# One decoder kernel for 16 images: the row inverse of five images in two single-rate parts, and new job orders

## The chip, the cores and the metric

The kernel runs on the 8 cores of one Trainium2 chip, each with its five engines: TensorE (PE in the rows, its weight loads PEld), VectorE (DVE), ScalarE (ACT), GpSimd (POOL) and SyncE (SP). The metric is the device time of the slowest core in microseconds, and the profile is that of the slowest core of one execution.

## The reference

Sixteen images of 256x256 go through three stages. First a three-level Haar transform whose detail bands are weighted by a softmax over dot products of the coefficients with weight maps, and whose coarsest band is weighted by a sigmoid, followed by the inverse transform:

```python
for (h, v, d), (Wd, bd) in zip(reversed(details), det_params):
    flat = jnp.stack([h, v, d], axis=1).reshape(B, -1)
    w = jax.nn.softmax(flat @ Wd + bd, axis=-1)
    rec = _idwt2(rec, h * w[:, 0, None, None], v * w[:, 1, None, None], d * w[:, 2, None, None])
```

Then layer norm, causal attention with 16 heads over the 256 rows of each image, and a residual sum. Then layer norm and a gated recurrence that steps over the images, and a last residual sum:

```python
ft = jax.nn.sigmoid(xt @ wf.T + c @ uf.T + bf)
it = jax.nn.sigmoid(xt @ wi.T + c @ ui.T + bi)
gt = jnp.tanh(xt @ wc.T + c @ uc.T + bc)
c = ft * c + it * gt
...
h = jnp.tanh(jnp.einsum('tbi,oi->tbo', x, wo) + c_final @ uo.T + bo)
```

Everything is float32.

## The kernel before

Every core computes the keys and values of all 16 images, but only 32 of each image's 256 rows (its own rows) as queries, as inputs of the recurrence and as output. An image lies as two tiles of 128 rows by 256 columns side by side, 512 columns in all.

The jobs of one image, by the names in the order of TensorE's program: **Y** is the row transform (one fp32 product of 512 columns, line 1504), fed by the Haar steps along each row (`haar`, lines 356 and 358), which VectorE makes for image 0 and GpSimd for the others. ScalarE copies Y from PSUM into `yh`. VectorE forms ten **dot products** of an image with the weight maps (`image_dots`, line 1006, into `dot_junk`); for groups of two or three images it sums them (`tok_sums`, TensorE's **SUM**, line 1536), and after ScalarE's exponential it makes the band scales `band_s` (`tok_weights`). The four column bands of `yh` are then scaled in place, by ScalarE for images 0 to 3 and by GpSimd for the others (`scale_bands`, line 406). **Z** is the row inverse (one fp32 product of `row_inv` with the scaled `yh`, line 1555). An fp32 product appears as two records in the trace.

From Z, ScalarE takes the variance (line 632), GpSimd the deviation (`reciprocal_std`, lines 417 and 419), and ScalarE writes the normalised copy `xs` (line 641). **TX** transposes it (line 1563); ScalarE rounds it to the single-rate type into `xt_hi` and VectorE makes the remainder `xt_lo` (line 1155), so that **K** and **V** are made of single-rate products of 256 columns (line 1488), with weights that are split in the same way (`wh_hi`, `wh_lo`). The three weight foldings **WH** are fp32 products. **Q** serves a pair of images, **S** are the scores, VectorE takes row maxima (line 1136), ScalarE exponentials and normalises, **T0** and **T1** transpose, **PV** (pairs) and **WO** (groups of four or two images) end the attention. SyncE gathers each image's own rows by DMA from `xs` into `own`; GpSimd's `reciprocal_std` of image n waits for the gather of image n - 2. GpSimd brings the own rows back through the column inverse (`own_features`, an outer and an inner half). **TX2**, **FI**, **G** and **X** are the recurrence's input products of a group, **SCAN** its products for images 0 to 10, **PUT_X** and **STATE** those for 11 to 15, **CU** the last. **WARM** are products that nothing uses.

Each engine works strictly through its own list of jobs, which is written out by hand: `PE_PROGRAM` for TensorE and lists of calls for the others. Semaphores tie them together. The staged results go through five PSUM banks in the order of TensorE's program.

Of the kernel before, what the change touches and what calls it, by code (L numbers as in the profile page):

```python
# [58 lines left out]
SCALED_ON_ACT = range(4)  # L59
FINAL_ON_DVE, FINAL_ON_POOL = (1, 3, 4), (0, 2)  # L60
# [27 lines left out]
def back_group(image):  # L88
# [25 lines left out]
    ("STATE", 13), ("G", 4), ("PUT_X", 14), ("STATE", 14), ("PUT_X", 15), ("STATE", 15), ("X", 4), ("WARM", 2),  # L114
    ("CU", 0),
# [24 lines left out]
def build(nc, x, maps, first_consts, second_consts, late_consts, qkv, ffn, rest, out):  # L140
    ctx = ExitStack()
    with ctx:
# [26 lines left out]
        ones = sb("ones", [P, P])  # L169

# [37 lines left out]
        act_spare = sb("act_spare", [P, TILES])  # L208

        var = sb("var", [P, 2, TILES])  # L210
        square_junk = sb("square_junk", [P, 2, TILES, D])
# [19 lines left out]
        xo = sb("xo", [P, len(BACK_GROUPS), D])  # L231
# [13 lines left out]
        c_wide = sb("c_wide", [P, KT, P // OWN, OWN])  # L245
# [18 lines left out]
        wh_hi_done = sem("wh_hi_done")  # L264
        u_high_done, u_left_done, u_mid_done, u_split = (sem(k) for k in (
# [47 lines left out]
        raw_map = map_raw[:, :, :, :].rearrange("p j i c -> p (j i) c")  # L313

# [85 lines left out]
        def _(pool):  # L400
            def scale_bands(n):

                at = n % YH_RING
                pool.wait_ge(tok_done, tok_group(n) + 1)
                for b, (first, end) in enumerate(BANDS):
                    last = pool.tensor_scalar(yh[:, at, :, first:end], yh[:, at, :, first:end], band_s[:, n, b:b + 1], None,  # L406
                                              ALU.mult)
                last.then_inc(scaled, 1)
# [73 lines left out]

            pool.wait_ge(dve_set, 1)
            map_low()
            haar(pool, "pool", 1)
            haar(pool, "pool", 2)
            haar(pool, "pool", 3)
            haar(pool, "pool", 4)
            haar(pool, "pool", 5)
            reciprocal_std(0)  # L490
            reciprocal_std(1)
            haar(pool, "pool", 6)
            keep_std(0)
            keep_std(1)
            scale_bands(4)
            reciprocal_std(2)
            haar(pool, "pool", 7)
            keep_std(2)
            haar(pool, "pool", 8)
            reciprocal_std(3)  # L500
            reciprocal_std(4)
            keep_std(3)
            haar(pool, "pool", 9)
            haar(pool, "pool", 10)
            haar(pool, "pool", 11)
            scale_bands(5)
            scale_bands(6)
            keep_std(4)
            reciprocal_std(5)
            own_features(0, OUTER)  # L510
            reciprocal_std(6)
            keep_std(5)
            haar(pool, "pool", 12)
            scale_bands(7)
            keep_std(6)
            haar(pool, "pool", 13)
            reciprocal_std(7)
            scale_bands(8)
            keep_std(7)
            scale_bands(9)  # L520
            reciprocal_std(8)
            own_features(0, INNER)
            haar(pool, "pool", 14)
            reciprocal_std2(0)
            reciprocal_std(9)
            scale_bands(10)
            haar(pool, "pool", 15)
# [3 lines left out]
            own_features(1, OUTER)  # L531
            own_features(1, INNER)
            keep_std(9)
            keep_std(10)
            scale_bands(12)
            reciprocal_std(11)
            reciprocal_std2(1)
            keep_std(11)
            reciprocal_std(12)
            own_features(2, OUTER)  # L540
            scale_bands(13)
            reciprocal_std(13)
            scale_bands(14)
            keep_std(12)
            reciprocal_std(14)
            keep_std(13)
            keep_std(14)
            scale_bands(15)
            own_features(2, INNER)
            reciprocal_std(15)  # L550
            own_features(3, OUTER)
            reciprocal_std2(2)
            keep_std(15)
            own_features(3, INNER)
            own_features(4, OUTER)
            reciprocal_std2(3)
            own_features(4, INNER)
# [4 lines left out]
        def _(act):  # L562
# [62 lines left out]
            def variances(n):  # L625

                full(act, "Z", n)
                if n >= 2:

                    act.wait_ge(std_ready, n - 1)  # L630
                for i in range(TILES):
                    last = act.activation(square_junk[:, n % 2, i, :], bank("Z", n)[:, i * D:(i + 1) * D], ACT.Square,  # L632
                                          scale=D ** -0.5, accum_out=var[:, n % 2, i:i + 1])
                last.then_inc(var_ready, 1)
# [96 lines left out]
            take_x(0)  # L731
            split_wh(2)
            take_xt_hi(0)
            take_y(5)
            variances(1)
            take_x(1)
            take_k(0)
# [1140 lines left out]
```

## Time and profile before

| | us |
|---|---|
| Three timed runs | 223.53, 224.0, 225.11; median 224.0 |
| The profiled execution | 224.42 |
| Its span on the slowest core (core 1) | 222.7 |
| Spans of the eight cores | 218.9 to 222.7 |
| TensorE busy | 197.5 (89%) |
| VectorE busy | 167.6 (75%) |
| ScalarE busy | 150.6 (68%) |
| GpSimd busy | 116.7 (52%) |

The rows count microseconds from the start of the span. A busy share is an average over stretches with different limits, so the stretches are read one by one. The ends of matmuls are modelled and overlap, so that the spacing of their starts, or the chain of waits, tells what a product costs in a row of others. Of TensorE's granted clock, 1.00 is the upper level (2.4 GHz) and 0.50 the lower (1.2 GHz).

### The profile page before, as it was taken

The page shows a single profiled execution, that of the slowest core. Times are in us where ns is not written, and L with a number is a line of the kernel's source. Part 1 is how long each engine was busy: PE and PEld are TensorE (multiplying, and loading weights), DVE is VectorE, ACT ScalarE, POOL GpSimd, SP SyncE. Part 2 cuts the span into 40 slices and gives each one's busy share as a digit, 9 for nine tenths or more (in the row PEclk, how much of TensorE's full clock was granted, in tenths as well). Part 3 has the DMA queues.
Part 4 walks back from the last instruction along what each step waited for, and adds up shares of the span by engine and source line. Part 5 has one row for each costly group of instructions (what it writes and reads, how often), then busy time and mean ns, then how long its engine had stood idle before and what let it go on. Part 6 is the DMA issues. An engine that isn't in the chain of part 4 may idle for free.

```text
span 222.7 us, 7856 instructions; the slowest of 8 cores (218.9 to 222.7 us)
## 1 busy us (share of the span) xinstructions
PE 197.5 (89%) x2890; PEld 163.9 (74%) x2890; DVE 167.6 (75%) x864; ACT 150.6 (68%) x484; POOL 116.7 (52%) x265
## 2 busy tenths in 40 slices
PE   8386296799998999989999999999999999999870
PEld 8273273685675876868888878798879889899760
DVE  1389996797878989968899888876756668775354
ACT  2051148769879999779977987897969998411112
POOL 0199602789599849997139771366355610310003
PEclk9999769999969999999999999999999999999996
DMA  5999960000000000000000000000000000000003
GB/s 98 303 302 369 339 238 1 4 15 9 0 9 1 9 0 10 7 9 4 0 3 10 3 13 9 5 3 0 9 15 1 10 3 6 0 3 3 6 1 94
DMA packets 3957, 10.72 MB, mean 48 GB/s; under 512 B 848, under 2 KB 1872, under 8 KB 3664
## 3 DMA queue, kind: packets, MB, share of 16 engines
q1 hardware_dynamic: 3776, 9.97, 13.8%
q8 instruction: 23, 0.38, 0.7%
q10 hardware_dynamic: 144, 0.26, 0.6%
q14 instruction: 14, 0.11, 0.2%
HBM read 9.18 MB, written 0.52 MB: 44 GB/s over the span
## 4 chain that ended last, share of the span: by engine, by line
PE 67%; DVE 10%; ACT 9%; POOL 7%; DMA 3%; issue 3%; DVEq 0%; POOLq 0%
PE stage L1488 28%; PE stage L1555 5%; PE scores L1654 5%; PE scores L1629 4%; PE stage L1663 4%; DVE dot_junk L1006 4%; PE stage L1504 3%; DMA xin<-x_in_d 3%; PE small L1590 2%; PE stage L1563 2%; POOL yh L406 2%; PE small L1488 2%; PE stage L1681 2%; POOL rstd L419 2%; PE small L1591 2%
## 5 line engine op out<-in xcount | busy, mean ns | idle before, releaser
L1006 DVE CUSTOM_DVE_ANT_1 dot_junk<-yh,wmap 128x128 f32<-128x128 f32 (+1 forms) x144 | 45.6, 375 | 1.2 <-ACT yh L590 0.8
L406 POOL TENSOR_SCALAR yh<-yh,band_s 128x64 f32<-128x64 f32 (+2 forms) x48 | 33.2, 708 | 7.0 <-DVE y_mean L1086 7.0
L650 ACT ACTIVATE probs<-scores,neg_max 128x128 f32<-128x128 f32 x64 | 26.8, 443 | 0.4 <-DVE neg_max L1136 0.2
L1136 DVE CUSTOM_DVE_ANT_0 scores<-scores,const 128x128 f32<-128x128 f32 x64 | 21.3, 384 | 6.8 <-PE scores L1654 6.7
L658 ACT ACTIVATE probs<-probs,row_inv_sum 128x128 f32<-128x128 f32 (+1 forms) x60 | 24.3, 483 | 1.5 <-DVE row_inv_sum L1142 1.5
L417 POOL TENSOR_SCALAR var<-var 128x2 f32<-128x2 f32 x16 | 4.2, 263 | 39.6 <-ACT square_junk L632 35.1
L1488 PE MATMUL stage<-xt_hi,wh_hi 128*128 128x256 f32 x64 | 20.5, 321 | 1.1 <-DVE xt_lo L1155 1.1
L1504 PE MATMUL stage<-y,const 128*128 128x512 f32 x32 | 16.6, 605 | 3.6 <-DVE y L358 3.6
L1488 PE MATMUL stage<-wh_hi,xt_hi 128*128 128x256 f32 x64 | 19.5, 305 | 0.0
L1488 PE MATMUL stage<-xt_lo,wh_hi 128*128 128x256 f32 x64 | 18.5, 289 | 0.0
L1488 PE MATMUL stage<-xt_hi,wh_lo 128*128 128x256 f32 x64 | 18.4, 287 | 0.0
L1488 PE MATMUL stage<-wh_hi,xt_lo 128*128 128x256 f32 x64 | 17.9, 280 | 0.0
L1488 PE MATMUL stage<-wh_lo,xt_hi 128*128 128x256 f32 x64 | 17.9, 279 | 0.0
L1555 PE MATMUL stage<-yh,const 128*128 128x512 f32 x32 | 17.0, 612 | 0.7 <-POOL yh L406 0.7
L641 ACT ACTIVATE xs<-stage,rstd 128x256 f32<-128x256 f32 x32 | 13.6, 485 | 5.3 <-POOL rstd L419 5.1
L623 ACT COPY probs_t<-stage 128x384 f32<-128x384 f32 x32 | 15.1, 492 | 2.3 <-PE stage L1663 2.3
L590 ACT COPY yh<-stage 128x512 f32<-128x512 f32 x16 | 9.7, 606 | 10.2 <-PE stage L1504 10.2
L1663 PE MATMUL stage<-const,probs 128*128 128x128 f32 x96 | 15.4, 286 | 0.0
L1590 PE MATMUL small<-c_parts,u_parts 128*128 128x64 bf16 x132 | 15.3, 190 | 0.0
L1591 PE MATMUL small<-c_parts,u_parts 128*128 128x64 bf16 x132 | 15.2, 190 | 0.0
L472 POOL TENSOR_TENSOR ln<-ln,neg_half 128x1 f32<-128x1 f32 x5 | 3.1, 614 | 23.0 <-DVE ln L1173 23.0
L1592 PE MATMUL small<-c_parts,u_parts 128*128 128x32 bf16 x132 | 15.1, 178 | 0.0
(174 smaller groups left out, 685.9 us busy)
## 6 DMA issues: line engine op xcount, KB each, us to landing
xin<-x_in_d SPq DMA_DIRECT2D x7, 512.0 KB, 18.9
w_rest<-rest_in_d SPq DMA_DIRECT2D x1, 1280.0 KB, 18.3
w_ffn<-ffn_in_d SPq DMA_DIRECT2D x1, 1024.0 KB, 23.4
map_raw<-maps_in_d SPq DMA_DIRECT2D x1, 768.0 KB, 9.2
qkv_raw<-qkv_in_d SPq DMA_DIRECT2D x1, 768.0 KB, 14.2
own<-xs SPq DMA_DIRECT2D x32, 16.1 KB, 1.8
xin<-x_in_d SPq DMA_DIRECT2D x2, 256.0 KB, 8.3
const<-second_in_d SPq DMA_DIRECT2D x1, 448.0 KB, 10.7
```

The lines of the kernel that those rows point to most:

```text
L406: last = pool.tensor_scalar(yh[:, at, :, first:end], yh[:, at, :, first:end], band_s[:, n, b:b + 1], None, ALU.mult)
L623: act.copy(probs_t[:, 2 * (n % 2) + m], bank(f"T{m}", n)[:, 0:SC_W]).then_inc(free_sem(f"T{m}", n), 1)
L650: act.activation(probs[:, n % 2, m, first:end], scores[:, m, first:end], ACT.Exp, scale=-1.0, bias=neg_max[:, j:j + 1], accum_out=row_sum[ ...
L658: act.activation(probs[:, n % 2, m, first:end], probs[:, n % 2, m, first:end], ACT.Copy, scale=row_inv_sum[:, j:j + 1]).then_inc(probs_rea ...
L1006: dve.tensor_tensor_reduce(junk, yh[:, at, :, first:end], weights, 1.0, 0.0, ALU.mult, ALU.add, level_dots[:, n, 0:1] if col == 9 else dot ...
L1136: last = dve.tensor_tensor_reduce(at, at, causal[:, first:end], 1.0, HIGHEST, ALU.add, ALU.min, neg_max[:, 2 * m + part:2 * m + part + 1])
L1488: last = pe.matmul(dst, lhs, rhs, start=(n == 0), stop=(n == len(terms) - 1))
L1504: pe.matmul(bank("Y", n), row_fwd, y[:, n % Y_RING].rearrange("p i c -> p (i c)"), start=True, stop=True)\
L1555: pe.matmul(bank("Z", n), row_inv, yh[:, at].rearrange("p i c -> p (i c)"), start=True, stop=True)\
L1590: pe.matmul(both, u_parts[:, 0, w, k, cols], two, start=(k == 0), stop=False)
L1591: pe.matmul(both, u_parts[:, 1, w, k, cols], two, start=False, stop=False)
L1663: last = pe.transpose(bank(f"T{m}", n)[:, cols], probs[:, n % 2, m, cols], ident)
```

## The change

Three things change.

Z of images 11 to 15 becomes two products of the single-rate type that add up in PSUM. GpSimd's scaling writes its result rounded into `yz_hi` (two slots) and leaves `yh` as it is; VectorE's new `split_z` multiplies `yh` by the scale again and subtracts the rounded part into `yz_lo` (one slot). ScalarE copies `row_inv` once to the single-rate type. The scaling of image n + 2 waits for Z n, the split of image n + 1 too.

GpSimd gets a `hold(n)`, which waits until the dots of the first n images are made and then writes a spare tile: one ahead of image 3's Haar steps, one later.

The lists of all four engines are written anew. The normalisation of image 15 on VectorE counts on a semaphore of its own, and some buffers now share memory (`xo` with `map_raw`, `c_wide` with `map_half`, one `square_junk` instead of two).

```diff
+TWO_PART_Z = range(11, IMAGES)
...
-    ("Y", 2), ("Y", 3), ("SUM", 0), ("WH", 1), ("WH", 2), ("Y", 4), ("Z", 0), ("WARM", 3), ("Y", 5), ("TX", 0),
+    ("Y", 2), ("SUM", 0), ("WH", 1), ("Y", 3), ("Y", 4), ("Z", 0), ("Z", 1), ("WH", 2), ("TX", 0), ("Y", 5),
...
+        row_inv_r = sb("row_inv_r", [P, P], F32R)
+        yz_hi, yz_lo = sb("yz_hi", [P, 2, TILES, D], F32R), sb("yz_lo", [P, TILES, D], F32R)
...
+        def z_high(n):
+            return yz_hi[:, n % 2]
...
                 pool.wait_ge(tok_done, tok_group(n) + 1)
+                if n - 2 in TWO_PART_Z:
+                    full(pool, "Z", n - 2)
+                dst = z_high(n) if n in TWO_PART_Z else yh[:, at]
                 for b, (first, end) in enumerate(BANDS):
-                    last = pool.tensor_scalar(yh[:, at, :, first:end], yh[:, at, :, first:end], band_s[:, n, b:b + 1], None,
+                    last = pool.tensor_scalar(dst[:, :, first:end], yh[:, at, :, first:end], band_s[:, n, b:b + 1], None,
                                               ALU.mult)
...
+            def hold(n):
+                pool.wait_ge(dots_done, DOTS * n)
+                pool.memset(pool_spare[:, :], 0.0)
...
+            def copy_row_inv():
+                act.wait_ge(const_in, 16)
+                act.copy(row_inv_r[:, :], row_inv).then_inc(row_inv_set, 1)
...
+            def split_z(n):
+
+                at = n % YH_RING
+                dve.wait_ge(scaled, n + 1 - len(SCALED_ON_ACT))
+                if n - 1 in TWO_PART_Z:
+                    full(dve, "Z", n - 1)
+                for b, (first, end) in enumerate(BANDS):
+                    last = dve.scalar_tensor_tensor(out=yz_lo[:, :, first:end], in0=yh[:, at, :, first:end],
+                                                    scalar=band_s[:, n, b:b + 1], in1=z_high(n)[:, :, first:end].bitcast(F32),
+                                                    op0=ALU.mult, op1=ALU.subtract)
+                last.then_inc(z_low_done, 1)
...
-                pe.matmul(bank("Z", n), row_inv, yh[:, at].rearrange("p i c -> p (i c)"), start=True, stop=True)\
-                    .then_inc(full_sem("Z", n), 1)
+                if n in TWO_PART_Z:
+                    pe.wait_ge(row_inv_set, 1)
+                    pe.wait_ge(z_low_done, n + 1 - TWO_PART_Z.start)
+                    pe.matmul(bank("Z", n), row_inv_r[:, :], z_high(n).rearrange("p i c -> p (i c)"), start=True, stop=False)
+                    pe.matmul(bank("Z", n), row_inv_r[:, :], yz_lo[:, :, :].rearrange("p i c -> p (i c)"), start=False, stop=True)\
+                        .then_inc(full_sem("Z", n), 1)
...
```

Of the lists, three places are shown as they stand in the program. The first is GpSimd's at the start, before the change, where image 2's Haar steps end and image 3's begin:

```order
L356 TENSOR_TENSOR y<-haar_lo 128x2x32 [waits haar_step]
L358 TENSOR_TENSOR y<-haar_lo 128x2x32
L356 TENSOR_TENSOR haar_lo<-xin 128x256 [waits haar_step,x_loaded1]
L358 TENSOR_TENSOR y<-xin 128x2x128
L356 TENSOR_TENSOR haar_lo<-haar_lo 128x128 [waits haar_step]
```

And after it, at the same place (line numbers have moved):

```order
L363 TENSOR_TENSOR y<-haar_lo 128x2x32 [waits haar_step]
L365 TENSOR_TENSOR y<-haar_lo 128x2x32
L495 MEMSET pool_spare 128x2 [waits dots_done]
L363 TENSOR_TENSOR haar_lo<-xin 128x256 [waits haar_step,x_loaded1]
L365 TENSOR_TENSOR y<-xin 128x2x128
```

The hold stands between the two images; all that GpSimd does later is behind it.

The second is TensorE's start, before the change, from the first weight folding (`qkv_raw`) to TX 0 (`xs`); `y` is Y, `yh` Z, `level_dots` SUM, `ones` WARM:

```order
L1488 MATMUL stage<-qkv_raw,const 128x256 x4
L1504 MATMUL stage<-y,const 128x512 x2
L1536 MATMUL stage<-level_dots,ones 128x24
L1488 MATMUL stage<-qkv_raw,const 128x256 x8
L1504 MATMUL stage<-y,const 128x512
L1555 MATMUL stage<-yh,const 128x512
L1484 MATMUL small<-ones 128x128 x3
L1504 MATMUL stage<-y,const 128x512
L1563 MATMUL stage<-const,xs 128x128 x4
```

After it:

```order
L1526 MATMUL stage<-qkv_raw,const 128x256 x4
L1542 MATMUL stage<-y,const 128x512
L1574 MATMUL stage<-level_dots,ones 128x24
L1526 MATMUL stage<-qkv_raw,const 128x256 x4
L1542 MATMUL stage<-y,const 128x512 x2
L1600 MATMUL stage<-yh,const 128x512 x2
L1526 MATMUL stage<-qkv_raw,const 128x256 x4
L1608 MATMUL stage<-const,xs 128x128 x4
```

SUM 0 now comes ahead of image 3's Y, and the third folding stands behind Z 0 and Z 1.

The third is VectorE's list at the first split. Before the change, `xt_lo` of image 9 and what follows it, a reciprocal of row sums, a copy of means and the gate inputs:

```order
L1155 TENSOR_TENSOR xt_lo<-stage,xt_hi 128x512 [waits xt_hi_ready]
L1142 RECIPROCAL row_inv_sum<-row_sum 128x2 [waits exp_done]
L1093 COPY means<-stage 128x6 [waits stage_full2]
L1202 TENSOR_TENSOR pre<-small,x_gate 128x192 [waits stage_free1,stage_full1,small_full]
L1204 TENSOR_TENSOR pre<-pre,small 128x192 [waits pre_step]
```

After it, from the same `xt_lo` on:

```order
L1176 TENSOR_TENSOR xt_lo<-stage,xt_hi 128x512 [waits xt_hi_ready]
L1203 SCALAR_TENSOR_TENSOR yz_lo<-yh,band_s,yz_hi 128x2x128 [waits scaled]
L1203 SCALAR_TENSOR_TENSOR yz_lo<-yh,band_s,yz_hi 128x2x64
L1203 SCALAR_TENSOR_TENSOR yz_lo<-yh,band_s,yz_hi 128x2x32 x2
L1157 ISA scores,neg_max<-scores,const 128x128 [waits s_full,late_const_in]
L1157 ISA neg_max 128x1
```

The split of image 11 stands directly behind image 9's `xt_lo`, with a row maximum of S behind it.

## Rows read from the trace of the kernel before

**Rows 1.** Stretches of the span: length, busy time and instructions per engine, granted clock, DMA.

```profile
core 1: us, PE busy (x) PEld busy (x) DVE busy (x) ACT busy (x) POOL busy (x), PEclk, DMA share, GB/s
16.00:40.00 24.00, 15.21 (x52) 10.10 (x51) 21.47 (x119) 10.30 (x29) 11.12 (x25) 0.86 0.65 230
60.00:97.00 37.00, 34.84 (x432) 26.66 (x433) 33.41 (x176) 32.96 (x107) 33.03 (x70) 0.95 0.02 6
97.00:188.00 91.00, 91.00 (x1558) 78.23 (x1557) 68.78 (x370) 78.84 (x268) 46.51 (x113) 1.00 0.02 6
198.00:216.00 18.00, 16.75 (x411) 15.90 (x407) 8.93 (x43) 2.62 (x7) 0.73 (x2) 1.00 0.01 3
```

**Rows 2.** Who waited for whom: total us, times, longest.

```profile
PE stage L1536 <- DVE level_dots L1054: 4.0, 1, 4.0
...
POOL var L417 <- DMA own<-xs: 4.4, 2, 3.7
```

**Rows 3.** VectorE in time: start, length; dots of images 0, 1 and of 3.

```profile
15.12 0.44 DVE L1006 CUSTOM_DVE_ANT_1 dot_junk<-yh,wmap 128x256 f32<-128x256 f32 x1 [0.23 <-DVE wmap L987]
...
17.48 0.37 DVE L1006 CUSTOM_DVE_ANT_1 dot_junk<-yh,wmap 128x128 f32<-128x128 f32 x1
...
24.10 0.62 DVE L1006 CUSTOM_DVE_ANT_0 dot_junk<-yh,wmap_a 128x64 f32<-128x64 f32 x1
...
31.47 0.42 DVE L1006 CUSTOM_DVE_ANT_1 dot_junk<-yh,wmap 128x256 f32<-128x256 f32 x1
...
32.95 0.29 DVE L1006 CUSTOM_DVE_ANT_1 dot_junk<-yh,wmap 128x128 f32<-128x128 f32 x1
...
33.80 0.22 DVE L1006 CUSTOM_DVE_ANT_0 dot_junk<-yh,wmap_a 128x64 f32<-128x64 f32 x1
```

**Rows 4.** GpSimd in time: Haar steps, a scaling, own features.

```profile
17.67 0.66 POOL L356 TENSOR_TENSOR haar_lo<-xin 128x256 f32<-128x256 f32 x1
...
25.57 0.29 POOL L358 TENSOR_TENSOR y<-haar_lo 128x64 f32<-128x64 f32 x1
...
92.05 3.36 POOL L406 TENSOR_SCALAR yh<-yh,band_s 128x256 f32<-128x256 f32 x4
...
100.29 0.48 POOL L467 TENSOR_SCALAR h<-h,own 128x256 f32<-128x256 f32 x1
```

**Rows 5.** Short stretches: length, TensorE's busy time, granted clock, DMA.

```profile
16.00:22.20 6.20, 3.71 (x13) 1.00 1.00 365
22.20:26.20 4.00, 0.01 (x2) 0.79 0.95 331
26.20:32.60 6.40, 6.40 (x19) 0.60 0.85 297
62.00:66.00 4.00, 4.00 (x20) 0.57 0.03 8
```

**Rows 6.** The chain that ended last, in time: start, us, what.

```profile
26.19 0.59 PE stage L1536 x2
26.78 5.86 PE stage L1488 x16
...
34.40 0.85 ACT square_junk L632 x4
...
35.83 0.85 POOL rstd L419
...
37.69 0.64 PE stage L1563 x4
...
54.39 1.42 PE stage L1488 x12
...
127.78 0.86 PE stage L1555 x2
...
166.08 0.86 PE stage L1555 x2
```

**Rows 7.** Groups of VectorE instructions by line: count, busy us, mean ns.

```profile
L1231 DVE SCALAR_TENSOR_TENSOR gate<-gate,c 128x64 f32<-128x64 f32 x16 | 3.8, 239 | 7.7 <-ACT gate L711 6.0 <-ACT gate L707 1.5
...
L1180 DVE SCALAR_TENSOR_TENSOR u_left<-w_rest,u_parts 128x512 f32<-128x512 f32 x3 | 2.1, 684 | 0.0
```

More of the change, by code:

```diff
@@ L486, in _ @@
             haar(pool, "pool", 2)
+            hold(2)
             haar(pool, "pool", 3)
@@ L735, in _ @@
             variances(1)
             take_x(1)
+            take_y(5)
+            tok_exps(1)
             take_k(0)
-            tok_exps(1)
-            split_u_high(1)
-            take_xt_hi(1)
-            scale_bands(2)
-            take_v(0)
-            take_y(6)
-            variances(2)
-            take_k(1)
+            take_xt_hi(1)
+            take_y(6)
+            split_u_high(0)
+            take_v(0)
+            scale_bands(2)
+            scale_bands(3)
+            take_k(1)
@@ L759, in _ @@
-            normalise(0, 0)
             normalise(0, 1)
-            take_x(4)
-            tok_exps(2)
-            exps(1, 0)
-            exps(1, 1)
-            take_k(3)
-            take_y(8)
-            take_probs_t(0, 0)
-            take_probs_t(0, 1)
+            take_probs_t(0, 0)
+            variances(4)
+            exps(1, 0)
+            tok_exps(2)
+            exps(1, 1)
+            take_probs_t(0, 1)
+            take_k(3)
+            take_y(9)
+            take_x(4)
             normalise(1, 0)
+            take_v(3)
@@ L799, in _ @@
+            take_y(11)
+            exps(3, 1)
+            take_y(12)
+            take_x(6)
+            take_k(5)
+            normalise(3, 0)
+            split_u_mid(0)
+            take_probs_t(2, 1)
+            take_v(5)
             normalise(3, 1)
-            take_probs_t(2, 1)
             take_probs_t(3, 0)
+            take_xt_hi(6)
+            take_y(13)
             take_probs_t(3, 1)
-            take_xt_hi(6)
+            variances(7)
             exps(4, 0)
-            variances(7)
@@ L806, in _ @@
-            take_y(12)
+            exps(4, 1)
+            normalise(4, 0)
             take_x(7)
-            exps(4, 1)
+            split_u_high(2)
+            split_u_mid(1)
+            normalise(4, 1)
+            split_u_mid(2)
+            take_xt_hi(7)
+            take_v(6)
             take_k(6)
-            normalise(4, 0)
-            take_xt_hi(7)
-            split_u_mid(2)
+            take_y(14)
+            exps(5, 0)
             variances(8)
-            take_v(6)
-            exps(5, 0)
+            exps(5, 1)
@@ L853, in _ @@
+            take_k(9)
+            gate_tanh(1)
+            normalise(7, 1)
+            take_v(9)
+            take_probs_t(7, 1)
+            take_xt_hi(10)
+            variances(11)
+            take_x(11)
             exps(8, 0)
+            exps(8, 1)
+            normalise(8, 0)
             gate_tanh(2)
-            take_probs_t(6, 1)
-            exps(8, 1)
-            take_xt_hi(10)
-            take_probs_t(7, 0)
-            take_v(9)
-            variances(11)
-            take_probs_t(7, 1)
@@ L862, in _ @@
             take_k(10)
-            normalise(8, 0)
-            take_x(11)
+            take_xt_hi(11)
+            variances(12)
+            take_v(10)
             normalise(8, 1)
+            take_x(12)
+            tok_exps(5)
+            take_probs_t(8, 0)
+            apply_ln2(1)
             exps(9, 0)
-            take_v(10)
-            take_xt_hi(11)
-            take_y(15)
-            apply_ln2(1)
+            take_k(11)
+            exps(9, 1)
             normalise(9, 0)
-            take_k(11)
@@ L1361, in _ @@
+            invert_sums(5, 1)
+            take_means(3)
+            image_dots(13, 0)
+            split_u_low(1)
+            row_maxima(6, 0)
+            split_u_low(2)
             row_maxima(6, 1)
-            tok_sums(4)
-            take_logits(4)
+            tok_weights(4)
+            invert_sums(6, 0)
             take_xt_lo(8)
-            invert_sums(6, 0)
-            image_dots(13, 0)
+            image_dots(13, 1)
+            image_dots(14, 0)
+            take_means(4)
+            invert_sums(6, 1)
@@ L1403, in _ @@
+            split_z(12)
+            next_state(2)
+            take_xt_lo(11)
+            invert_sums(8, 1)
+            add_attention(1)
+            row_maxima(9, 0)
+            take_scan(3)
+            row_maxima(9, 1)
+            take_queries(5)
+            invert_sums(9, 0)
+            keep_x(0)
             invert_sums(9, 1)
-            take_logits(5)
+            tok_weights(5)
             row_maxima(10, 0)
-            tok_weights(5)
+            take_xt_lo(12)
             next_state(3)
+            split_z(13)
@@ L1554, in job_z @@
                     pe.wait_ge(scaled, n + 1 - len(SCALED_ON_ACT))
-                pe.matmul(bank("Z", n), row_inv, yh[:, at].rearrange("p i c -> p (i c)"), start=True, stop=True)\
-                    .then_inc(full_sem("Z", n), 1)
+                if n in TWO_PART_Z:
[4 more added lines that the diff above has]
+                        .then_inc(full_sem("Z", n), 1)
+                else:
+                    pe.matmul(bank("Z", n), row_inv, yh[:, at].rearrange("p i c -> p (i c)"), start=True, stop=True)\
+                        .then_inc(full_sem("Z", n), 1)
             def job_tx(n):
```

453 lines of the change are left out of this document (213 added, 240 removed), and 38 rows, old and new, of the table PE_PROGRAM.

## The prediction

> **What bounds the kernel now.** The profiled execution took 224.42 us, 222.7 of them its span; the three timed runs have a median of 224.0, so 0.42 comes off at the end. I read the table by stretches first [rows 1]. From 97 to 188 us TensorE is busy 91.00 of 91.00 us at the full granted clock, while VectorE has 68.78, ScalarE 78.84 and GpSimd 46.51: there only less TensorE work, or an earlier begin, moves the end. Between 60 and 97 TensorE has 34.84 of 37 and the other three 33 each: everything is nearly full, so a lead can be kept but hardly made. From 16 to 40 TensorE has 15.21 of 24, at a mean clock of 0.86. That is the loose stretch.
>
> The list of waits, next, names the largest hole in it: TensorE stood 4.0 us for the last step of the first token sums on VectorE [rows 2]. VectorE's timeline shows why that came so late. The 20 dot products of images 0 and 1 ran from 15.12 to 24.72, while the ten of image 3 took 2.55 (31.47 to 34.02): 9.6 were paid for what image 3's pace makes 5.1 [rows 3]. Beside them GpSimd made the Haar steps of images 3, 4 and 5, from 17.67 to 25.86 [rows 4]; beside image 3's dots it stood idle. In the hole the granted clock fell (0.79 over 22.2 to 26.2, 0.60 over 26.2 to 32.6 [rows 5]), and the two weight foldings behind it took 5.86 on the chain of waits [rows 6]. They are eight fp32 products of 256 columns, half a row transform's 512 each, which takes 0.86: 3.4 at the full clock, so 2.4 went to the clock.
>
> **The change part by part.** *The hold at the start.* GpSimd now waits for these 20 dots before it begins image 3. At 17.48 five were done. The fifteen left are, at image 3's pace, its last five (32.95 to 34.02, 1.07) and a whole image (2.55): done at 21.1, a gain of 3.6. The token sums after them ran beside GpSimd before and do so again, at the same price, and SUM 0 begins at 22.6 instead of 26.2 [rows 6]. What does the hold delay? Its own queue: images 3 to 6 now run from 21.1, at 2.73 each (8.19 for three [rows 4]), until 32.0, and the first deviation (variance to reciprocal root) stands behind them. Its variance would be there at about 30.5. On TensorE the Y products of images 3 and 4 wait for GpSimd until 24 and 27, which leaves gaps; on ScalarE image 0's normalised copy stands behind the copy of the third folding. Followed along both queues, TX 0 begins at 34 instead of 37.7, with Z 1 done where Y 5 was, the same size: 3.7 earlier. If the clock falls again in the gaps, the three foldings ahead of it cost up to 2.4 more, which leaves 1.3. I take 3.0, nearer to the full clock, since TensorE's stop ahead of SUM 0 shrinks to 1.4 and the 2.5 idle between 16 and 22.2 left the clock at 1.00 [rows 5].
>
> Here the Trainium skill speaks. By "GPSIMD Engine Reference", section Specifications, GpSimd shares its SBUF interfaces with VectorE and contends with VectorE instructions that have two SBUF inputs. The dots have, and the rows above agree. But the new split of Z's input has them too, so by that rule it is slowed in its turn: at the dots' ratio, 9.6 to 5.1, five splits would take 11.5 us of VectorE where I reckon 6 below, still within the idle time named there.
>
> *The two-part products.* Each of Z 11 to Z 15 is now one fp32 product of 512 columns, 0.86 on the chain, the first at 127.78 and the last at 166.08, all in the full stretch. K is 12 single-rate products of 256 columns in 1.42, 0.118 each [rows 6]; two of 512 are 0.47. Saved: 0.39 each, 1.95 in all, on the bounding engine. The other end is nothing, if such a product ran no faster than fp32; K's columns speak against it, and more than 0.39 is not in the column count. *VectorE's low part* is four operations, for 256, 128, 64 and 64 columns. The nearest rows, of the same operation, are 684 ns for 512 columns and 239 for 64 [rows 7]; on the line through them the four are 430 + 303 + 239 + 239, 1.2 us, between 0.7 (as one operation) and 2.3 (at the dots' ratio). Five are 6 us; VectorE is idle 22 between 97 and 188 [rows 1], and that covers them. *GpSimd's rounded part* replaces the scaling in place with the same four operations, 3.36 where a row shows them [rows 4]; a write dearer by 1 us each falls into 44 idle us. *ScalarE* makes one more copy, of the row inverse, within 12 idle us.
>
> *The waits that this adds.* Z n now waits for GpSimd and then VectorE. Behind the split on VectorE stand row maxima and state steps, and behind those ScalarE's exponentials and TensorE's S. At Z 12 it is tightest, since GpSimd scales image 12 only after Z 11's deviation: variance to deviation 2.3 (34.40 to 36.68 [rows 6]), scaling 3.36, split 1.2, together 6.9. TensorE has K 10 and V 10 in between, 2.84, and PV 3, SCAN 2, SUM 5, TX 11, S 9 and one T, by the chain's pieces about 4 more: 6.8. Z 13 to 15 have more. I cost these waits at nothing; where that cover fails is the second rival.
>
> *The new order between 40 and 97.* Before it scales image 8, GpSimd now also does image 14's Haar steps (2.7) and the inner half of group 0's own features (three operations of up to 0.48, 1.4 [rows 4]). TensorE's extra work ahead of Z 8 is Y 13, Y 14 and WO 0, three times 0.86, 2.6. GpSimd falls behind by 1.5, where it had 4.0 idle of 37. The bounds are 0 and 4.1; I take 1.0. The second hold waits for dots long made and costs its memset. *The end.* Gate products of the last group move ahead of the last state products; TensorE is idle 1.25 of the 18 us from 198 [rows 1], so between nothing and 1.2; I take 0.3.
>
> Sum: 224.42 - 3.0 - 1.95 + 1.0 - 0.3 = 220.2, and with the 0.42 off, 219.8: I predict that.
>
> **The rivals.** *The lead is lost.* GpSimd's extra work costs its full 4.1 and the clock falls early, leaving 1.3: 224.0 - 1.3 - 1.95 + 4.1 - 0.3 = 224.6; with one of the two, 222.9 or 221.5. For it: 33 of 37 us busy on three engines at once. Against: all three begin their backlog earlier too. I put it at 222.8. That the products miss the single rate belongs here as well: 221.8.
>
> *VectorE's queue waits for GpSimd at the splits.* GpSimd can stand 3.7 for a gather at the deviation [rows 2], which now stands directly ahead of scalings. Then 2.3 + 3.7 + 3.36 + 1.2 is 10.6 against the 6.8 of cover, and all that is queued behind the split is late by 3.8. This decides from the point where a split ends more than 6.8 after the Z before it; at two or three of the five images, 8 to 11 us come on top: 228 to 231, slower. For it: both queues are strict. Against: GpSimd is busy half of that stretch, and of two such waits only one was long.
>
> *More comes back.* Between 62 and 66 the clock was at 0.57 [rows 5], which is 1.7 us of products. If that stretch keeps the full clock, the early one too (0.7 more) and GpSimd loses nothing (1.0), it is 219.8 - 3.4 = 216.4.
>
> **How the numbers follow.** Chances: forecast 0.54 (its own range 217.8 to 221.8), more comes back 0.15, lead lost 0.19, VectorE's queue 0.12. The range may leave out 0.2: its lower end, 215.8, takes in the case of more, its upper, 224.9, the worst sum of the lost lead with a little for the timing; beyond it lies VectorE's queue. A difference under 1%, 2.24 us, can hardly be told from none by a measurement of this kernel, so the bounds are 221.8 and 226.2. Faster are the first two cases but for the forecast's edge, 0.66; within 1% most of the lost lead and that edge, 0.22; slower the queue, 0.12.
>
> **What would show it.** Right: the dots of images 0 and 1 end near 21 and SUM 0 begins near 22.6; TX 0 begins near 34; Z 11 to 15 take about 0.47 on the chain; TensorE is still full from about 95 on. Wrong: dots no faster behind the hold, so that GpSimd was not what slowed them; a clock below 1.00 for long between 22 and 34; TensorE idle ahead of Z 8 for GpSimd; S or T products that wait for ScalarE after each split.

## The result: slower by about 1%

The changed kernel took 226.89 us (median of six runs, 226.29 to 228.66) where the kernel before took 224.14 beside it: a ratio of 1.014, 95% interval 1.008 to 1.020. A second set of twelve runs, made later, gave 1.006 (1.002 to 1.010). Forecast were 219.8 us and a range up to 224.9.

Ratios here and below leave out the executions in which one die ran longer at a lower clock, the medians in us do not, and the profiled execution (227.19 us) is itself one whose second die did (median 224.1 us at 0.959, against 220.8 at 0.973), so I read core 3 of the first die, with cores 6 and 7 beside it. The spans and mean granted clocks of three of the eight cores:

```profile
core 3: 220.3 us, clock 0.981
...
core 6: 224.7 us, clock 0.952
core 7: 225.5 us, clock 0.958
```

The five left out lie between 220.5 and 223.4. Before, the eight were 218.9 to 222.7. Some cores are still within that, and the time is that of the slowest.

**The start.** VectorE's dots of image 1 in time (core 3), its first and its last:

```profile
18.20 0.43 DVE L1027 CUSTOM_DVE_ANT_1 dot_junk<-yh,wmap 128x256 f32<-128x256 f32 x1
...
21.11 0.08 DVE L1027 DVE_READ_ACCUMULATOR2_ANT level_dots<- 128x1 f32 x1
```

Behind the hold ten dots take 2.99, and the dots end at 21.2 where 24.72 stood before [rows 3]. The first token sums begin at 23.37, where the chain had 26.19 [rows 6]. But the first transposes, TX 0, on core 3 of the changed kernel and then on core 0 of the kernel before:

```profile
34.19 0.63 PE L1608 MATMUL stage<-const,xs 128*128 128x128 f32 x4 [1.51 <-ACT xs L657]
```

```profile
34.64 0.63 PE L1563 MATMUL stage<-const,xs 128*128 128x128 f32 x4 [1.51 <-ACT xs L641]
```

The 37.69 of [rows 6] is core 1, the latest of the eight. Over all cores TX 0 began at 34.6 to 37.7 before (median 35.5), and begins at 33.4 to 36.0 now (median 34.7). The first token sums moved by 2.2 in the median (25.2 to 23.0), TX 0 by 0.8. Three later kernels with the same start (`a_again`, `a_fill`, `a_haar15`) have TX 0 at medians of 33.9 to 35.2, which would make it 0.3 to 1.6.

**The middle.** Two stretches of [rows 1] (length, busy time and instructions of PE, PEld, DVE, ACT, POOL, clock, DMA), on core 3 of the kernel before and then on core 3 of the changed one:

```profile
60.00:97.00 37.00, 35.49 (x446) 26.75 (x445) 32.28 (x169) 33.45 (x110) 34.27 (x70) 1.00 0.02 6
97.00:188.00 91.00, 90.74 (x1592) 77.83 (x1591) 71.14 (x378) 78.32 (x265) 45.59 (x111) 1.00 0.02 6
```

```profile
60.00:97.00 37.00, 33.37 (x428) 24.68 (x427) 33.07 (x179) 32.50 (x108) 35.98 (x77) 1.00 0.02 6
97.00:188.00 91.00, 89.28 (x1589) 79.03 (x1588) 74.47 (x376) 78.68 (x271) 44.85 (x109) 1.00 0.02 6
```

From 60 to 97 GpSimd is busy 35.98 of 37, where this core had 34.27, and TensorE has lost 2.1 us of work (35.49 to 33.37). From 97 on TensorE stands 1.7 of the 91 us, where it stood 0.3. TensorE's waits from 60 to 110 on this core, and those of the kernel before on the same core:

```profile
PE stage L1542 <- POOL y L365: 1.8, 1, 1.8
PE stage L1583 <- ACT xs L657: 1.7, 1, 1.7
PE stage L1526 <- issue: 1.0, 1, 1.0
PE stage L1608 <- ACT xs L657: 0.7, 1, 0.7
```

```profile
PE scores L1654 <- ACT probs L650: 0.6, 1, 0.6
PE stage L1555 <- POOL yh L406: 0.5, 1, 0.5
PE small L1488 <- ACT xt_hi L665: 0.3, 1, 0.3
```

5.2 us of holes stand where 1.4 stood. The three large ones are Y 13 at 83.7 (it waits for image 13's Haar steps), WO 0 at 89.7 (directly behind the attention product whose result it needs) and MEAN 3 at 102.8. The first two stand on all eight cores. The hole of 1.7 at MEAN 3 stands on five (0, 2, 3, 6 and 7); on cores 1 and 4 it is split between SUM 4, a few jobs earlier, and MEAN 3, and on core 5 only 0.7 is left. Core 4's two:

```profile
PE stage L1574 <- issue: 0.8, 1, 0.8
...
PE stage L1583 <- ACT xs L657: 0.7, 1, 0.7
```

The hole at MEAN 3 on core 3 in the chain of waits:

```profile
97.06 0.57 POOL haar_lo L363
...
100.01 0.57 POOL ln L482
...
100.86 0.22 POOL var L427
...
101.14 0.72 POOL rstd L429
101.89 0.85 ACT xs L657 x2
...
102.78 0.39 PE stage L1583 x2
```

MEAN 3 takes the PSUM bank that Z 8 had, five staged jobs earlier. The bank is free when ScalarE has written image 8's normalised copy; that copy needs image 8's deviation, and in GpSimd's list the deviation stands behind image 15's Haar steps, which Y 15 takes only more than 15 us later.

**The clock.** Core 6, the stretch behind that hole, and the 16 products of FI 0, directly behind image 8's transposes, on core 3 and then on core 6:

```profile
100.00:110.00 10.00, 8.28 (x72) 6.99 (x72) 7.88 (x43) 6.98 (x23) 2.21 (x7) 0.70 0.02 5
```

```profile
105.49 1.79 PE stage L1526 x16
```

```profile
107.53 3.41 PE stage L1526 x16
```

Four cores (0, 2, 6, 7), all with the hole of 1.7, have a clock of 0.70 to 0.83 between 100 and 110; from TX 8 to TX 9 they take 11.9 to 13.3, the other four 11.2. On core 5 the clock was 0.83 between 80 and 90, behind the hole at Y 13. Earlier the change gained clock: between 60 and 66 six of the eight cores had 0.72 to 0.84 before, and all eight have 1.00 now.

**The products.** The two parts and the splits, grouped by form (count, busy us, mean ns of one):

```profile
L1596 PE MATMUL stage<-yz_hi,row_inv_r 128*128 128x512 f32 x5 | 2.4, 482 | 0.0
L1597 PE MATMUL stage<-yz_lo,row_inv_r 128*128 128x512 f32 x5 | 2.0, 392 | 0.0
...
L1203 DVE SCALAR_TENSOR_TENSOR yz_lo<-yh,band_s,yz_hi 128x256 fp32r<-128x256 f32 x5 | 2.7, 543 | 0.5 <-PE stage L1597 0.3 <-POOL yz_hi L416 0.2
L1203 DVE SCALAR_TENSOR_TENSOR yz_lo<-yh,band_s,yz_hi 128x64 fp32r<-128x64 f32 x10 | 2.4, 277 | 0.0
L1203 DVE SCALAR_TENSOR_TENSOR yz_lo<-yh,band_s,yz_hi 128x128 fp32r<-128x128 f32 x5 | 2.0, 399 | 0.0
```

A split is 1.4 by the busy time of these rows. In the chain the products follow each other faster, 0.47 a pair:

```profile
125.91 0.24 PE stage L1596
126.15 0.23 PE stage L1597
```

### The profile page after: what moved, and what is told of

It is laid out like the page before. It is cut to its first block, busy times and chain, and to the rows that moved or that the text cites. A ratio compares the mean times of both kernels' runs of the same rounds, so it can differ in the third digit from the quotient of the medians.

```text
span 225.5 us, 7891 instructions; the slowest of 8 cores (220.3 to 225.5 us)
## 1 busy us (share of the span) xinstructions
PE 200.2 (89%) x2890; PEld 165.5 (73%) x2890; DVE 173.3 (77%) x884; ACT 150.4 (67%) x485; POOL 115.4 (51%) x267
## 4 chain that ended last, share of the span: by engine, by line
PE 57%; POOL 19%; DMA 7%; ACT 6%; DVE 3%; issue 3%; SPq 2%; DVEq 0%; POOLq 0%
PE stage L1526 25%; POOL yh L416 7%; DMA qkv_raw<-qkv_in_d 6%; PE scores L1699 4%; PE scores L1674 4%; PE stage L1711 4%; POOL y L365 3%; POOL haar_lo L363 3%; PE small L1635 2%; POOL rstd L429 2%; PE stage L1608 2%; PE stage L1729 2%; PE stage L1600 2%; PE small L1636 2%; ACT yh L625 2%
## 5 line engine op out<-in xcount | busy, mean ns | idle before, releaser
L1027 DVE CUSTOM_DVE_ANT_1 dot_junk<-yh,wmap 128x128 f32<-128x128 f32 (+1 forms) x144 | 44.1, 364 | 0.6 <-issue 0.4
L1526 PE MATMUL stage<-xt_hi,wh_hi 128*128 128x256 f32 x64 | 19.6, 307 | 0.1
L639 ACT COPY probs_t<-stage 128x384 f32<-128x384 f32 x32 | 15.7, 498 | 5.1 <-PE stage L1711 5.1
L416 POOL TENSOR_SCALAR yh<-yh,band_s 128x64 f32<-128x64 f32 (+2 forms) x28 | 18.9, 692 | 0.0
L1711 PE MATMUL stage<-const,probs 128*128 128x128 f32 x96 | 16.4, 286 | 0.0
L1526 PE MATMUL stage<-xt,w_ffn 128*128 128x128 f32 (+1 forms) x120 | 16.1, 290 | 0.0
L1526 PEld LDWEIGHTS stage<-xt,w_ffn 128*128 128x128 f32 x120 | 15.4, 206 | 0.5 <-issue 0.4
L1699 PE MATMUL scores<-k_t,q_diag 32*32 32x256 f32 (+1 forms) x512 | 14.7, 339 | 0.6 <-ACT probs L666 0.5
```

The lines of the kernel that those rows point to most:

```text
L416: last = pool.tensor_scalar(dst[:, :, first:end], yh[:, at, :, first:end], band_s[:, n, b:b + 1], None, ALU.mult)
L639: act.copy(probs_t[:, 2 * (n % 2) + m], bank(f"T{m}", n)[:, 0:SC_W]).then_inc(free_sem(f"T{m}", n), 1)
L1027: dve.tensor_tensor_reduce(junk, yh[:, at, :, first:end], weights, 1.0, 0.0, ALU.mult, ALU.add, level_dots[:, n, 0:1] if col == 9 else dot ...
L1526: last = pe.matmul(dst, lhs, rhs, start=(n == 0), stop=(n == len(terms) - 1))
L1699: last = pe.matmul(scores[32 * c:32 * c + 32, half, first:end], q_diag[rows, c, i, :], k_t[rows, (first_image + image) % K_RING, m, 0:end ...
L1711: last = pe.transpose(bank(f"T{m}", n)[:, cols], probs[:, n % 2, m, cols], ident)
```

## The experiments

Fifteen kernels, each timed beside the kernel before. Theory **Q**: the new orders lost the time, through GpSimd's queue. **S**: the splits and their waits. **H**: the hold, by keeping GpSimd standing. **C**: the granted clock falls behind holes, and the cores on which it does set the time.

**The three parts apart.** `a_fp32_z`: no image in two parts.

```diff
-TWO_PART_Z = range(11, IMAGES)
+TWO_PART_Z = range(0)
-            split_z(11)
...
-            split_z(15)
```

> The changed kernel with Z 11 to 15 as one fp32 product again, scaled in place by GpSimd and not split by VectorE; orders and holds stay as changed. If GpSimd's queue between 54 and 103 us is what lost the time (theory Q), the five products were a true gain of 0.39 us each, and this kernel is slower than the changed one by 1.5 to 2.0: about 228.6 us, at least 3.5 above the kernel before. If the splits and the waits behind them cost the time (theory S), it is faster than the changed one: 225 or less.

Measured: 227.83, ratio 1.014 (1.010 to 1.018). That is against S, but no firmer by the time alone: the changed kernel itself was measured at 1.014 and at 1.006. The traces are firmer: from TX 10 to TX 15, which takes in the five products, the median core takes 45.9 here and 44.2 in the changed kernel. With two parts the stretch is 1.7 shorter, close to the 1.95 of the products, and the list of TensorE's waits from 110 to 200 is empty on core 3 of the changed kernel.

`a_no_hold`:

```diff
-            hold(2)
             haar(pool, "pool", 3)
```

> The changed kernel without the first hold: GpSimd begins image 3's Haar steps at about 17 us again and does not stand 5.1 us for the dots of images 0 and 1. If that standing is what GpSimd lacks later (theory H), its queue is early again at 54 us and this kernel is faster than the changed one by 2 to 4: 223 to 225 us. If it is the order of the queue behind it (theory Q), the dots are slow again (SUM 0 near 26), the early lead of 2.4 is gone, and nothing of the later loss comes back: within 1% of the changed kernel, 225 to 229 us.

Measured: 229.36, 1.019 (1.014 to 1.023). TX 0 began at 36.5 to 38.6, median 37.7: 3.0 later than with the hold. H falls. In these orders the hold is worth having; the new orders alone would start later than the old ones.

`b_hold`, the kernel before with the hold:

```diff
             haar(pool, "pool", 2)
+            hold(2)
             haar(pool, "pool", 3)
```

> The kernel before with the first hold alone, in its own orders. There GpSimd stood 8.1 us for the first variance, from 24 to 32, so that the hold is covered. Theory Q: SUM 0 at 23 to 24 instead of 26.2, and of that lead of 2.4 some 1 to 2.4 reach the end: 221.7 to 223.2 us. Theory H: GpSimd is late by the hold for the rest, and the time is 224 us or more.

Measured: 223.59, 0.993 (0.991 to 0.996), a gain of 1.5, in Q's sense but above its times. SUM 0 hardly moved (median 25.0): there Y 3 stands ahead of it and needs image 3's Haar steps, now behind the hold. TX 0 moved by 0.3 in the median, so where the rest of the 1.5 comes from stays open. Part of it may be the clock between 60 and 70, which fell on three cores of the profiled execution here and on six before.

`b_hold_two_z` adds the two-part products to that:

```diff
-... ("Z", 13), ("K", 12), ("MEAN", 5), ("S", 11), ...
+... ("K", 12), ("MEAN", 5), ("S", 11), ("Z", 13), ...
-... ("Z", 14), ("SCAN", 5), ("K", 13), ...
+... ("SCAN", 5), ("K", 13), ("Z", 14), ...
...
             row_maxima(8, 1)
+            split_z(11)
             next_state(2)
...
             take_scan(3)
+            split_z(12)
...
             take_xt_lo(12)
+            split_z(13)
...
             take_xt_lo(13)
+            split_z(14)
...
+            split_z(15)
             take_xt_lo(14)
```

> The kernel before in its own orders with the first hold and the two-part products of Z 11 to 15: the splits stand in VectorE's queue where the scalings are done, Z 13 and Z 14 stand behind the key products that came after them, and ScalarE's squares of images 13 and 14 with them. Theory Q (the new orders alone lost the time, hold and products are gains): 1.5 for the hold and 1.95 for the products less than 1 for waits at Z 13 and 14, so 220 to 222.5 us. Theory S (the splits cost it): 224 us or more.

Measured: 226.57, 1.009 (1.006 to 1.012). Q's number missed. TensorE's largest waits from 115 to 200 (core 2), none of which the kernel with the hold alone has:

```profile
PE stage L1612 <- ACT xs L661: 1.3, 2, 0.8
PE stage L1530 <- DVE xt_lo L1180: 0.9, 2, 0.5
PE stage L1600 <- DVE yz_lo L1207: 0.4, 1, 0.4
```

These are 2.6 us for the splits and what stands behind them. From TX 10 to TX 15 the median core takes 47.6, where the kernel with the hold alone takes 44.9: 2.7 more although the products give 1.95, so that the splits and the moved products cost some 4.6 there, of which the waits shown are 2.6 and the rest isn't placed. VectorE itself stood once for GpSimd at a split, for 1.9 (core 2). S is right in these orders and not in the changed ones: the two-part products pay only with an order that leaves room for the splits.

**The place.** `a_rs8` moves the deviation of image 8:

```diff
             scale_bands(9)
+            reciprocal_std(8)
             haar(pool, "pool", 15)
             keep_std(7)
             reciprocal_std2(0)
-            reciprocal_std(8)
```

> The changed kernel with one step of GpSimd's queue moved: the deviation of image 8 stands ahead of image 15's Haar steps, the deviation of image 7's kept copy and the first own features' deviation, and not behind them. Theory Q: the hole of 1.7 us near 102 closes to under 0.5, the clock stays at 1.00 behind it on all cores, and the slowest core gains 2 to 4 us: 223 to 225 us. Theory H (the hold) and theory S (the splits): within 1% of the changed kernel.

Measured: 228.33, 1.018 (1.013 to 1.023). The hole doubled, and it stands on all eight cores. Rows of GpSimd, ScalarE and TensorE in time (core 3):

```profile
97.31 0.47 POOL L427 TENSOR_SCALAR var<-var 128x2 f32<-128x2 f32 x1 [1.33 <-ACT square_junk L648]
...
101.18 0.55 POOL L482 TENSOR_TENSOR ln<-ln,neg_half 128x1 f32<-128x1 f32 x1
...
102.04 0.60 ACT L700 ACTIVATE xn<-h,ln 128x256 f32<-128x256 f32 x1 [3.15 <-POOL ln L484]
102.55 0.82 ACT L657 ACTIVATE xs<-stage,rstd 128x256 f32<-128x256 f32 x2
...
103.42 0.59 PE L1583 MATMUL stage<-y_mean,const 128*128 128x4 f32 x2 [3.42 <-ACT xs L657]
```

The deviation came early, at 97.31, and ScalarE could not use it: ahead of image 8's copy it stands 3.15 for the deviation of the own features (line 482), and that I had left behind the Haar steps, at 101.18 where it was at 100.01. Two queues held the bank, not one. `a_haar15` moves the Haar steps instead:

```diff
             scale_bands(9)
-            haar(pool, "pool", 15)
             keep_std(7)
             reciprocal_std2(0)
             reciprocal_std(8)
+            haar(pool, "pool", 15)
```

> The changed kernel with image 15's Haar steps alone moved behind the deviation of image 8 in GpSimd's queue, so that also the own features' deviation, for which ScalarE stands ahead of image 8's normalised copy, no longer waits 2.5 us for them. Theory Q+C (the hole near 102 us comes from this one place, and the clock's fall behind it is what the slow cores lose): the hole of 1.7 closes to under 0.3, no granted clock below 1.00 between 100 and 110 on any core, the slowest core at 222.5 to 224.5 us, against 225.2 with the hole filled by work. Rival (another wait takes the place, as with the deviation of image 8 moved alone): 226 us or more.

Measured: 223.0, 0.9945 (0.991 to 0.998): one call moved by three places, and the kernel beats the one before. The same part of the chain:

```profile
100.34 0.50 ACT xn L700
100.83 0.74 ACT xs L657 x2
...
101.62 0.39 PE stage L1583 x2
```

At MEAN 3 no wait is left on this core, and 0.2 at most on the others; no core is below 1.00 between 100 and 110, and all eight spans are 217.9 to 221.1. Q is shown for this place, and the falls went with the hole, as C has it.

**The clock by itself.** `a_again` is the changed kernel once more.

> The changed kernel as it is, beside the next three kernels, for comparison with them: 225.5 to 228.5 us, 1.0 to 1.8% above the kernel before. Expected on every core by theory Q: a hole of 1.5 to 1.8 us on TensorE near 102 us, ahead of the means of token group 3, and on some cores, not on all, a granted clock below 1.00 in the 10 us behind it.

Measured: 227.13, 1.006 (1.002 to 1.010). The expectation of the hole on every core missed: the hole of 1.7 stands on three cores (1, 3 and 4; spans 223.5, 225.4 and 223.6), and these three have a clock of 0.66 to 0.83 between 100 and 110. On cores 2, 6 and 7 the clock fell earlier, to 0.74 to 0.84 between 80 and 90 behind the hole at Y 13, and at most 0.8 is left at MEAN 3; on cores 0 and 5 the hole is split into 0.8 and 0.7, and the clock stayed at 1.00. `a_fill` puts work into the hole:

```diff
             def job_v(n):
-                for i in range(TILES):
+                for i in (*range(TILES), *range(TILES if n == 7 else 0)):
```

> The changed kernel with the value product of image 7 done twice (the second time over the first, with the same result): 12 more products of 0.12 us, 1.4 us of TensorE work, directly ahead of the hole of 1.7 us near 102. GpSimd's queue and every wait stay. Theory C (it is the granted clock that falls on some cores behind this hole, and these cores set the time): the falls between 100 and 110 go, the cores that would have had them are 1.5 to 3 us faster, and the slowest core is at 223.5 to 225.5 us although more work is done. Rival (only the wait counts, the clock is chance): the same time as the changed kernel or up to 0.5 us more.

Measured: 225.19, 1.002 (0.999 to 1.004): by the ratios 1.0 us less than `a_again` beside it for 1.4 us more work, though the two intervals overlap. The trace is plainer: on all eight cores the clock is 1.00 from 30 us to the last ten, and TX 8 to TX 9 takes 11.2 on each. C holds for this hole. Four kernels keep it as it was (the changed one, `a_again`, `a_fp32_z`, `a_no_hold`): 18 of their 32 cores have the hole of 1.7, and the clock fell on 13 of these; the other 14 have no wait over 0.8 there, and it fell on none. With 3.4 (`a_rs8`) it fell on 8 of 8; with no hole (`a_haar15`) or a filled one (`a_fill`), on 0 of 16. The length alone doesn't decide, though: a hole of 1.7 to 2.0 at Y 13 stands on all 56 cores of these seven kernels, and the clock fell behind it on 9. What else decides stays open.

**The rest of the stretch.** `a_haar_early` gives the Haar steps to GpSimd's idle times between 33 and 54:

```diff
             reciprocal_std(0)
+            haar(pool, "pool", 7)
             reciprocal_std(1)
+            haar(pool, "pool", 8)
             keep_std(0)
-            haar(pool, "pool", 7)
+            haar(pool, "pool", 9)
+            haar(pool, "pool", 10)
             reciprocal_std(2)
             keep_std(1)
-            haar(pool, "pool", 8)
+            haar(pool, "pool", 11)
             reciprocal_std(3)
...
```

> The changed kernel with one edit in GpSimd's queue: the Haar steps of images 7 to 12 and 14 stand some places earlier, so that they run in the 13 us in which GpSimd stood for variances between 33 and 54 us, and not between 54 and 103, ahead of the deviations and scalings that TensorE waits for. Theory Q: GpSimd no longer bounds 54 to 103, TensorE is full from 95 to 98 us on, and the early lead and the product gain stay: 220 to 223 us. Theories S (the splits) and H (the hold): no change, 225.5 to 228 us.

Measured: 229.23, 1.018 (1.014 to 1.022). The stretch from 34 to 60 in this kernel, and in the changed one (core 3):

```profile
34.00:60.00 26.00, 20.76 (x173) 15.80 (x172) 24.67 (x136) 16.70 (x53) 17.89 (x41) 0.93 0.01 4
```

```profile
34.00:60.00 26.00, 23.95 (x203) 18.07 (x204) 23.20 (x145) 20.02 (x65) 13.55 (x34) 1.00 0.02 5
```

GpSimd was busy 4.3 us longer, VectorE was busier and got less done (136 instructions for 145), and TensorE lost 3.2. In this stretch 48 dots took VectorE 16.14 us, where 47 took 12.26: GpSimd's idle time is where the dots run faster. This agrees with the Trainium skill, "GPSIMD Engine Reference", section Specifications: GpSimd contends with VectorE instructions that have two SBUF inputs. Of TensorE's new waits in the stretch on this core, 1.6 at the token sums and 1.5 at an `xt_lo` are for VectorE; the wait at S for ScalarE grew from 0.6 to 2.0.

`a_mend` is `a_haar15` with the other two holes closed on TensorE's side:

```diff
-... ("T1", 2), ("Y", 13), ("TX", 6), ("T0", 3), ("S", 4), ("T1", 3), ("Z", 7), ("PV", 1), ("WO", 0), ("K", 6), ...
+... ("T1", 2), ("TX", 6), ("T0", 3), ("S", 4), ("T1", 3), ("Z", 7), ("Y", 13), ("PV", 1), ("K", 6), ("WO", 0), ...
...
-            take_y(13)
             take_probs_t(3, 1)
             variances(7)
+            take_y(13)
```

> The same, and on TensorE Y 13 behind Z 7 (with ScalarE's copy of it behind the squares of image 7) and WO 0 behind K 6, where it stood directly behind the attention product whose result it needs. Theory Q+C: the holes of 1.8 and 1.0 us near 84 and 90 close too, so TensorE is full from about 80 on; 2 us less than with Haar 15 alone: 220.5 to 222.5 us. Rival (these two holes are only the last of the waits there, and GpSimd's queue stays behind them): within 0.8 us of Haar 15 alone.

Measured: 225.73, 1.0075 (1.004 to 1.011). TensorE ran ahead and met one hole of 2.9 on every core (core 3):

```profile
94.95 0.39 PE L1526 MATMUL stage<-wh_hi,xt_hi 128*128 128x256 f32 x1 [2.90 <-ACT xs L657]
```

Seven of eight cores fell behind it. `a_mend_fp32` is this kernel with `TWO_PART_Z = range(0)`.

> The kernel with the three moves, but Z 11 to 15 as one fp32 product again, scaled in place and not split. With no hole left that lets the clock fall, this prices the two-part products: 1.5 to 2.0 us slower than with them if the splits are covered (the prediction's 0.39 each), the same or faster if the splits cost what the products gain.

Measured: 227.69, 1.016 (1.011 to 1.021), 0.85% or 1.9 us above `a_mend` by the ratios: five times 0.38, in line with the 0.39 each that the products were to give.

`a_mend2` frees image 7's deviation in GpSimd's queue:

```diff
-            own_features(0, OUTER)
-            own_features(0, INNER)
             haar(pool, "pool", 14)
+            own_features(0, OUTER)
             reciprocal_std(7)
             scale_bands(8)
+            own_features(0, INNER)
...
-            add_attention(0)
             row_maxima(5, 0)
...
             first_state()
+            add_attention(0)
```

> The three moves, and in GpSimd's queue image 14's Haar steps ahead of the first own features, and the inner half of these behind the deviation of image 7 and the scaling of image 8; on VectorE the sum with the attention output, which needs the own features, stands behind the first state. Theory Q (with the three moves TensorE's two holes only joined into one of 2.9 near 93, because image 7's deviation still stood behind 7 us of other GpSimd work): that hole shrinks to under 0.8, the clock stays at 1.00 from 80 to 200, slowest core 220 to 222.5 us. Rival (ScalarE or VectorE holds image 7's copy in any case): the hole stays over 2 and the time at 225 or more.

Measured: 229.73, 1.024 (1.016 to 1.031). TensorE's largest waits from 78 to 110 (core 0):

```profile
PE stage L1526 <- DVE h L1185: 2.8, 1, 2.8
PE stage L1729 <- DVE xt_lo L1176: 1.1, 1, 1.1
PE stage L1600 <- ACT k_t L631: 1.1, 1, 1.1
```

K 7 now waits for the bank of WO 0, which VectorE empties in the sum that I had put later. GpSimd's queue, VectorE's queue and the banks stand close behind each other there, and each edit passed the wait to the next: what bounds 78 to 100 in the end isn't settled.

`a_mend_warm`, `a_mend2_warm` and `a_haar15_warm` add the same warming:

```diff
-... ("WARM", 8), ("Y", 1), ("WH", 0), ("Y", 2), ("SUM", 0), ...
+... ("WARM", 8), ("Y", 1), ("WARM", 8), ("WH", 0), ("Y", 2), ("WARM", 8), ("SUM", 0), ...
```

> The same, and eight warming products of 128 columns, about 1 us, ahead of the first weight folding, where TensorE waits some 2.4 us for the weights, and eight ahead of the first token sums, where it waits 1 to 3.5. Theory C: fewer cores show a granted clock below 1.00 between 16 and 32 us; these cores gain up to 1.5, the slowest core 0.5 to 1.5 less than without the warming. Rival (the work delays what it stands ahead of): the same or up to 1 us more.

> The same with the sixteen warming products at the start. Theory C (each hole that lets the clock fall costs the slowest core about 1 to 1.5): the clock at 1.00 from 14 to 200 on nearly all cores, the cores within 2 us of each other, slowest 219.5 to 221.5. Rival: no difference to the kernel without the warming, or slower by what the warming delays.

> The kernel with image 15's Haar steps moved, and the sixteen warming products at the start. Theory C: no core falls below 1.00 between 20 and 30 us, the slowest core 0.3 to 1.5 us less than without the warming, so 221.5 to 222.7. Rival: 223 us or more.

Measured: 226.85 (1.010), 230.02 (1.023) and 224.57, 0.999 (0.996 to 1.002). The falls between 20 and 30 went on every core, and nothing was gained; `a_haar15` without the warming was at 0.9945. Core 2 without and with it:

```profile
20.00:30.00 10.00, 6.92 (x17) 3.98 (x16) 9.27 (x35) 4.20 (x14) 9.46 (x23) 0.83 1.00 338
```

```profile
20.00:30.00 10.00, 7.80 (x37) 5.33 (x36) 9.14 (x44) 3.61 (x10) 7.28 (x17) 1.00 0.99 337
```

VectorE is nearly full there at either clock, and TX 0 came at a median of 34.2 without and 34.4 with it. In these kernels a low clock cost time between 80 and 120, where TensorE is what is waited for, and not between 20 and 30, where VectorE is.

## Why the prediction was wrong

**Failed: "The new order between 40 and 97", +1.0 within 0 to 4.1.** From TX 0 to the end the median core took 184.8 before (span 220.25 less 35.5) and 187.4 after (222.05 less 34.7). That is 2.6 more although the products gave 1.9: the orders cost 4.5, with what the clock took and gave back in it. On cores that kept the full clock from 40 on it is 183.6 and 183.9 before (cores 4 and 3) and 186.1 to 187.0 after (cores 1, 3 and 4), some 3 more, so that the orders cost nearly 5 without the clock; 3.8 of it are the holes from 60 to 110 (5.2 less 1.4) and the rest isn't placed. I counted what GpSimd gets to do ahead of image 8's scaling and looked for a wait at Z 8. There is none. The waits are at Y 13, WO 0 and MEAN 3, and the last lies beyond 97, where my sum took TensorE as full. I followed the queue up to the step that the diff moves and not what the same step's bank holds up five jobs later.

**Failed: the hold, -3.0.** The steps came as drawn: dots end at 21.2 (forecast 21.1), SUM 0 at 23.0 in the median (22.6), TX 0 at 34.7 (34). But 37.7 to compare with was the latest core before; the median was 35.5. So the term was 0.8 over the median core and 1.7 between the latest ones (37.7 to 36.0). The hold's own worth is larger in the new orders, 3.0 at TX 0, since they begin later without it.

**Missed: the clock.** I let it fall early only. It fell between 100 and 110, behind a hole, on a part of the cores, for 0.7 to 2.2 us on a core (`a_again` included), and the slowest sets the time. That is how a result above the range's end came about: the rival "The lead is lost" had the sign and GpSimd's lateness, with 224.6 at worst, but no wait behind 97 and no clock there. The first condition of the rival "More comes back" did come true, the full clock between 62 and 66. It was worth about 1 us where 1.7 was reckoned: before, the six cores whose clock fell there took 184.6 to 185.0 from TX 0 on. The orders lost more than that.

**Right: the two-part products.** 0.47 a pair, 1.9 in all. The splits took 1.4 each where 1.2 was reckoned (2.3 at the dots' ratio), and no wait for them is left in these orders. Waits behind the splits did come in the old orders, but only 1.9 of VectorE's standing there is for GpSimd, and not 3.8 on two or three images as the rival of VectorE's queue had it. The end's 0.3 was not tried by itself.

## What to carry to other kernels

When a step moves in one engine's list, follow also the buffer that it frees, and every engine that stands in line for it, not only the step's own result; in a stretch where TensorE is full, the first late release makes the hole. Read a lead on all cores, since the slowest core's row may be that core's own bad luck. And where the bounding engine's clock falls behind a hole, price the hole and the fall: closing a hole of 1.7 us with one moved call was worth 2.6 us here (1.006 to 0.9945, two sets of runs, each beside the kernel before).

## What was not expected of the hardware

Filling a hole with products that nothing needs made the kernel no slower and by the ratios faster, 1.002 for 1.006, with the granted clock kept at its upper level; the same filling at the start, where VectorE bounds, gave nothing. And a busier GpSimd can slow the kernel without TensorE waiting for it: with 4.3 us more of its work beside the dots, the dots took 3.9 us longer (one more dot among them) and TensorE lost 3.2 us of work in 26.
